# Third experts: sorted rows in 16 dense blocks with 39 masked units, and a packet of products ahead of their transposes

## The diff under test

The order is dense: no hash is rounded up to a block, so 2048 tokens fill 16 blocks. A block's two units take the experts of the hash of its first row. A hash can begin inside a block; seven extra units, one for each of hashes 1 to 7, run its second expert over the block in which it begins. Masks by row select what each of the 7 + 32 units adds. The second bias no longer goes into the results: the one-hot hashes are transposed and multiplied by the summed bias pairs on TensorE, and VectorE adds that to the residual. VectorE computes the blocks and masks after the indices. `rows2` is not filled at the start. GpSimd no longer sums the bias pairs, on which 40 of the 72 products before the second experts had waited; these are now 66. A packet of 50 bf16 products that nothing reads comes ahead of the transposes in `f2`, after the second of VectorE's weight copies.

```diff
-NZERO = 3
+NZERO = 2
...
-NBLK = (T * P + E * (P - 1)) // P
+NEXT = E - 1
+NU2 = NEXT + 2 * T
...
-            sp.dma_start(rows2.rearrange("(k p) d -> p k d", p=P), blank[:, :, :]).then_inc(sem("zeroed"), 16)
...
-            sp.dma_start(b2pair, A["L2_ffn_b2"].rearrange("(a e) d -> a e d", a=1).partition_broadcast(P)
-                         ).then_inc(sem("ld_b2"), 16)
+            sp.dma_start(b2a[:, :], A["L2_ffn_b2"]).then_inc(sem("ld_b2"), 16)
+            sp.dma_start(b2b[0:E - 1, :], A["L2_ffn_b2"][1:E, :]).then_inc(sem("ld_b2"), 16)
+            sp.dma_start(b2b[E - 1:E, :], A["L2_ffn_b2"][0:1, :]).then_inc(sem("ld_b2"), 16)
...
-            sorted_rows("f2", NBLK, rows2, srt2, outs2)
+            sorted_rows("f2", T, rows2, srt2, outs2)
...
-            pool.wait_ge(*at("ld_b2", 16))
-            pool.tensor_copy(b2first[:, :], b2pair[:, 0, :]).then_inc(sem("b2p"), 1)
-            pool.wait_ge(*at("b2p", 1))
-            for e in range(E):
-                pool.tensor_tensor(b2pair[:, e, :], b2pair[:, e, :], b2pair[:, e + 1, :] if e + 1 < E else b2first[:, :],
-                                   ALU.add).then_inc(sem("b2p"), 1)
...
+            def first2(n, e):
+                if n >= 2:
+                    pool.wait_ge(*at("f2_up", n - 1))
+                pool.tensor_tensor(wsel1[:, n % 2, :], w1_l2[:, e, :], one_bc, ALU.mult).then_inc(sem("f2_w1"), 1)
+            pool.wait_ge(*at("ld_w1_l2", 16))
+            for n in range(NEXT):
+                first2(n, (n + 2) % E)
             pool.wait_ge(*at("tabi", 1))
-            pool.wait_ge(*at("ld_w1_l2", 16))
-            for k in range(NBLK + 2):
-                if k < NBLK:
-                    first2(k, 0)
-                    first2(k, 1)
+            for k in range(T + 2):
+                if k < T:
+                    for a in range(2):
+                        first2(NEXT + 2 * k + a, pool.value_load(tabi[0:1, k, a:a + 1], min_val=0, max_val=E - 1))
                 if k >= 2:
-                    pool.wait_ge(*at("f2_y", 2 * (k - 1)))
+                    pool.wait_ge(*at("f2_y", NEXT + 2 * (k - 1)))
...
+                def up(n, s, k, first=False):
+                    pe.wait_ge(*at("f2_w1", n + 1))
+                    if not first:
+                        pe.wait_ge(*at("f2_h", n - 1))
                     for c in range(FC):
-                        r = mm(b4(a)[:, c, :], wsel1[:, a, c * P:(c + 1) * P],
-                               srtT[:, :].rearrange("p (k n) -> p k n", n=P)[:, k, :])
+                        r = mm(b4(s)[:, c, :], wsel1[:, s, c * P:(c + 1) * P], rows[:, k, :])
                     r.then_inc(sem("f2_up"), 1)
-                def down(k, a):
-                    pe.wait_ge(*at("f2_w2", 2 * k + a + 1))
-                    pe.wait_ge(*at("f2_h", 2 * k + a + 1))
-                    if later(k):
-                        pe.wait_ge(*at("f2_y", 2 * k + a - 1))
+                def down(n, s, first=False):
+                    pe.wait_ge(*at("f2_w2", n + 1))
+                    pe.wait_ge(*at("f2_h", n + 1))
+                    if not first:
+                        pe.wait_ge(*at("f2_y", n - 1))
                     for c in range(FC):
-                        x = mm(bank[4 + a][:, 0:D], hid2[:, a, c, :], wsel2[:, a, c, :], c == 0, c == FC - 1)
+                        x = mm(bank[4 + s][:, 0:D], hid2[:, s, c, :], wsel2[:, s, c, :], c == 0, c == FC - 1)
                     x.then_inc(sem("f2_dn"), 1)
-                up(0, 0)
-                up(0, 1)
-                down(0, 0)
-                with pe.Fori(1, NBLK) as k:
-                    up(k, 0)
-                    down(k - 1, 1)
-                    up(k, 1)
-                    down(k, 0)
-                down(NBLK - 1, 1)
...
-            for name, n, count in [("f1_idx", 3, 8), ("f1_idx", 4, 8), ("f1_gap", 1, 16)] + [
-                    ("b2p", e, 5) for e in range(1, E + 1)]:
+                for n in range(NEXT):
+                    up(n, n % 2, begun[n], n < 2)
+                    if n:
+                        down(n - 1, (n - 1) % 2, n < 3)
+                with pe.Fori(0, T) as k:
+                    up(2 * k + NEXT, 1, k)
+                    down(2 * k + NEXT - 1, 0)
+                    up(2 * k + NEXT + 1, 0, k)
+                    down(2 * k + NEXT, 1)
+                down(NU2 - 1, 0)
+            for name, n, count in [("f1_idx", 3, 8), ("f1_idx", 4, 8), ("f1_gap", 1, 50)]:
...
-            turn_rows("f2", srt2, NBLK)
-            pe.wait_ge(*at("f2_bte", 6))
+            pe.wait_ge(*at("f2_pre", 1))
+            for g in range(G):
+                for j in range(J):
+                    i = pe.transpose(b4(g if g < 3 else 5)[0:E, j, :], oh[:, 0, J * g + j, :], ident[:, :])
+                i.then_inc(sem("f2_ot"), 1)
+            pe.wait_ge(*at("f2_b2", 1))
+            for g in range(G):
+                pe.wait_ge(*at("f2_ote", g + 1))
+                for j in range(J):
+                    i = mm(b4(g if g < 3 else 5)[:, j, :], ohT[:, (J * g + j) * P:(J * g + j + 1) * P], b2a[:, :])
+                i.then_inc(sem("f2_bm"), 1)
+            pe.wait_ge(*at("exti", 1))
+            begun = [pe.value_load(exti[0:1, n:n + 1], min_val=0, max_val=T - 1) for n in range(NEXT)]
+            pe.wait_ge(*at("f2_w2", 2))
+            for _ in range(50):
+                mm(b4(3)[:, :, :], identb[:, :], onesb[:, :].unsqueeze(1).to_broadcast([P, 4, P]))
+            turn_rows("f2", srt2, T)
+            pe.wait_ge(*at("f2_bte", 4))
+            pe.wait_ge(*at("f2_bx", G))
...
+                act.wait_ge(*at("f2_ot", g + 1))
+                act.activation(ohT[:, J * g * P:J * (g + 1) * P], bank[g if g < 3 else 5][0:E, :], ACT.Copy
+                               ).then_inc(sem("f2_ote"), 1)
+            rows_turned("f2", T)
...
-            c(dve.tensor_tensor(cmp[:, :, 0:T], bc3(tot[:, :], [P, E, T], 2), bc3(thr[:, :], [P, E, T], 1), ALU.is_gt))
-            c(dve.tensor_reduce(nblk[:, 0, :], cmp[:, :, 0:T], AXX, ALU.add))
-            c(dve.tensor_tensor(cmp[:, :, 0:E], lowE[:, :, :], bc3(nblk[:, 0, :], [P, E, E], 1), ALU.mult))
-            c(dve.tensor_reduce(nblk[:, 1, :], cmp[:, :, 0:E], AXX, ALU.add))
-            c(dve.tensor_tensor(nblk[:, 2, :], nblk[:, 1, :], nblk[:, 0, :], ALU.add))
-            c(dve.tensor_scalar(nblk[:, 1, :], nblk[:, 1, :], float(P), None, ALU.mult))
-            c(dve.tensor_tensor(tA[:, :, :], tA[:, :, :], bc3(nblk[:, 1, :], [P, T, E], 1), ALU.add))
+            c(dve.tensor_tensor(cmp[:, :, 0:E], lowE[:, :, :], bc3(tot[:, :], [P, E, E], 1), ALU.mult))
+            c(dve.tensor_reduce(beg[:, 0, :], cmp[:, :, 0:E], AXX, ALU.add))
+            c(dve.tensor_tensor(tA[:, :, :], tA[:, :, :], bc3(beg[:, 0, :], [P, T, E], 1), ALU.add))
             chosen(c, 4)
             dve.tensor_copy(idx[:, :], gs[:, 4, :]).then_inc(sem("f2_idx"), 1)
-            c(dve.tensor_tensor(blkc[:, :, :], bc3(kio[:, 0:NBLK], [P, NBLK, E], 2),
-                                bc3(nblk[:, 2, :], [P, NBLK, E], 1), ALU.is_ge))
+            dve.wait_ge(*at("ld_b2", 48))
+            dve.tensor_tensor(b2a[:, :], b2a[:, :], b2b[:, :], ALU.add).then_inc(sem("f2_b2"), 1)
...
+            begins, row, first, hrow, hfirst, off, inv = [ext[:, n, :] for n in range(7)]
+            hash1, shape = kio[:, 1:E], [P, NEXT, E]
+            c(dve.tensor_tensor(cmp[:, 0:NEXT, 0:T], bc3(beg[:, 0, 1:E], [P, NEXT, T], 2),
+                                bc3(thr[:, :], [P, NEXT, T], 1), ALU.is_ge))
+            c(dve.tensor_reduce(begins, cmp[:, 0:NEXT, 0:T], AXX, ALU.add))
+            c(dve.tensor_scalar(row, begins, -1.0, None, ALU.add))
+            dve.tensor_copy(exti[:, :], row).then_inc(sem("exti"), 1)
...
+            c(dve.tensor_tensor(off, hrow, hash1, ALU.subtract))
+            c(dve.tensor_scalar(row, off, 1.0, None, ALU.is_equal))
+            c(dve.scalar_tensor_tensor(off, off, 0.0, row, ALU.is_equal, ALU.add))
+            c(dve.scalar_tensor_tensor(masks[:, 0:NEXT], inv, 0.0, off, ALU.is_equal, ALU.mult))
...
+            c(dve.memset(res2[:, :, :], 0.0))
+            for g in range(G):
+                dve.wait_ge(*at("f2_bm", g + 1))
+                dve.scalar_tensor_tensor(grp(X[:, :, :], g), b4(g if g < 3 else 5), 0.5, grp(X[:, :, :], g),
+                                         ALU.mult, ALU.add).then_inc(sem("f2_bx"), 1)
...
+            def second2(n, s, e, first=False):
+                if not first:
+                    dve.wait_ge(*at("f2_dn", n - 1))
+                copy_at(wsel2[:, s, :, :], w2_l2[:, e, :, :], 0.5).then_inc(sem("f2_w2"), 1)
+            def result2(n, s, k, mask):
+                dve.wait_ge(*at("f2_dn", n + 1))
+                wait_for(dve, "f2_y", n)
+                dve.scalar_tensor_tensor(res2[:, k, :], bank[4 + s][:, 0:D], mask, res2[:, k, :],
+                                         ALU.mult, ALU.add).then_inc(sem("f2_y"), 1)
+            counts = masks[:, NEXT:NU2].rearrange("p (k a) -> p k a", a=2)
```

(179 more changed lines are left out.)

## The program it belongs to

```python
x_flat = x.reshape(-1, d)                                   # 2048 x 128
h = jnp.mod(x_flat[:, :2].sum(axis=1).astype(jnp.int32), 8)
sel = jnp.stack([h, jnp.mod(h + 1, 8)], axis=1)
for e in range(8):                                          # W1e 128x512, W2e 512x128
    w = jnp.any(sel == e, axis=1) / 2
    y = jnp.maximum(x_flat @ W1e + b1e, 0.0) @ W2e + b2e
    acc = acc + w[:, None] * y
```

## Baseline

| | |
|---|---|
| time, median of 3 (lowest, highest) | 761.2 us (760.01, 761.37) |
| profiled execution: its time, its span | 761.36 us, 759.6 us |
| mean granted TensorE clock | 0.855 of full |
| busy: TensorE, VectorE, ScalarE, GpSimd | 77%, 56%, 37%, 29% |
| chain that ended last | TensorE 66%, VectorE 13%, ScalarE 7%, DMA 4%, DMA issue 3%, GpSimd 3% |

### Its profile

One profiled execution on the slowest core, in us unless ns is written; L12 is line 12 of the kernel. 1 busy time (PEld: TensorE's weight loads), 2 busy tenths in 40 slices (PEclk: granted clock), 3 DMA queues, 4 the chain that ended last, 5 costly groups with the idle time before them and its releaser, 6 DMA issues.

```text
span 759.6 us, 11737 instructions
## 1 busy us (share of the span) xinstructions
PE 585.5 (77%) x3611; PEld 402.8 (53%) x3611; DVE 425.7 (56%) x1177; ACT 281.1 (37%) x620; POOL 221.7 (29%) x226
## 2 busy tenths in 40 slices
PE   7826999952999669888699571069999277999997
PEld 5723777841455432333449441059999154555554
DVE  3216899966688762557712188105555666564443
ACT  6623454434566413333013220036666062322111
POOL 8101445332000040212543431728888200000000
PEclk9958999995699967889699855559999697999999
DMA  7859000024000000000520200130000200000000
GB/s 230 203 163 321 25 1 0 0 102 121 1 1 0 1 0 1 1 2 8 150 78 22 85 6 0 53 85 18 17 21 17 63 1 1 1 14 1 15 14 15
DMA packets 45762, 35.31 MB, mean 46 GB/s; under 512 B 4295, under 2 KB 39467, under 8 KB 45723
## 3 DMA queue, kind: packets, MB, share of 16 engines
q1 hardware_dynamic: 43451, 30.09, 14.0%
q0 software_dynamic: 2272, 4.72, 1.9%
HBM read 22.83 MB, written 11.97 MB: 46 GB/s over the span
## 4 chain that ended last, share of the span: by engine, by line
PE 66%; DVE 13%; ACT 7%; issue 4%; DMA 4%; SPq 3%; POOL 3%; POOLq 0%; ACTq 0%; DVEq 0%
PE bank L632 61%; PE bank L752 2%; POOL rows L540 2%; DVE st L1630 2%; SPq L396 1%; ACT R L1302 1%; DVE xr L1647 1%; DMA vwd<-R 1%; PE bank L730 1%; DVE work L1724 1%; DVE R L1889 1%; ACT work L1426 1%; DMA work<-outs 1%; DVE mv L1637 1%; DMA R<-rows 1%
## 5 line engine op out<-in xcount | busy, mean ns | idle before, releaser
L632 PE MATMUL bank<-m2T,work 128*128 128x128 f32 x752 | 102.5, 282 | 5.7 <-ACT accb L1473 4.6
L632 PEld LDWEIGHTS bank<-m2T,work 128*128 128x128 f32 x752 | 92.6, 194 | 13.6 <-issue 7.0
L632 PEld LDWEIGHTS bank<-R,work 128*128 128x128 f32 (+1 forms) x736 | 82.3, 184 | 18.6 <-issue 14.1
L632 PE MATMUL bank<-R,work 128*128 128x128 f32 (+2 forms) x736 | 89.0, 281 | 2.6 <-DVE X L1734 2.1
L632 PE MATMUL bank<-work,R 103*32 103x512 f32 (+1 forms) x320 | 84.3, 599 | 0.9 <-issue 0.9
L489 POOL TENSOR_TENSOR rstd<-ve,nhalf 128x4 f32<-128x4 f32 x28 | 29.3, 1063 | 176.1 <-DVE ve L1640 176.1
L1625 DVE TENSOR_SCALAR m2T<-R 128x512 f32 (+1 forms) x54 | 34.3, 636 | 81.8 <-PE bank L632 80.4
L632 PE MATMUL bank<-work,m1T 128*128 (+2 forms) x432 | 65.3, 296 | 1.3 <-ACT work L1493 1.3
L1540 ACT ACTIVATE work<-bank,b1T 128x128 f32<-128x128 f32 x184 | 52.6, 369 | 31.2 <-PE bank L632 31.2
L632 PEld LDWEIGHTS bank<-work,m1T 128*128 128x128 f32 x432 | 57.9, 197 | 3.2 <-ACT work L1493 1.9
L632 PE MATMUL bank<-R,grpque 32*128 32x308 f32 (+3 forms) x224 | 53.3, 496 | 8.2 <-ACT grpque L1368 4.0
(11 more groups left out here) (326 smaller groups left out, 968.0 us busy)
## 6 DMA issues: line engine op xcount, KB each, us to landing
R<-in_L_ffn_W SPq DMA_DIRECT2D x2, 2048.0 KB, 8.9
vwd<-R SPq DMA_DIRECT2D x4, 616.0 KB
R<-rows SPq DMA_DIRECT2D x9, 264.0 KB, 3.9
R<-vwd SPq DMA_DIRECT2D x4, 576.0 KB, 5.6
work<-outs SPq DMA_DIRECT2D x8, 256.0 KB, 3.9
R<-in_L_ffn_w SPq DMA_DIRECT2D x3, 512.0 KB
rows<-R SPq DMA_DIRECT2D x1, 1518.0 KB, 13.2
rows<-R SPq DMA_DIRECT2D x1, 1056.0 KB, 6.4
```

Of the source, the lines that this page charges most:

```text
L632: return pe.matmul(o, l, r, start=start, stop=stop)
```

## Measured

The changed kernel takes 739.89 us, median of four (729.43 to 743.64), where the kernel before, run beside it, takes 761.29 us (760.01 to 763.76). The profiled execution took 738.39 us, its span is 736.6 us (759.6 before), and the mean granted clock is 0.874 (0.855 before).

What follows compares the result with a forecast made beforehand. TensorE was taken to bound the third experts, with queued stores holding up the start. The sum was 761.2 - 12.6 - 1.8 - 2.5 - 1.3 - 6 = 737; the forecast was 737.5 us, range 731 to 744.

Steps and rivals of the forecast that it cites:

- Seven units fewer: Third experts: TensorE runs without a gap at about 1.8 us a unit, so 39 units instead of 46 save 12.6 us.
- The fill at the start: Start, SyncE's queue: without the rows2 fill the vwd stores land 4 to 7 us sooner, counted as 6.
- The full clock for the experts' start: Start of the third experts: the packet ends about when the rows land, so they begin at full clock, saving 1.8 us.
- Earlier index, fewer transposes, and these at the full clock: Ahead of the third experts: earlier index and 16 full-clock transposes instead of 24 give 2 to 3 us, summed as 2.5.
- Six products fewer ahead of the second experts: Ahead of the second experts: 72 products run on past the rows' landing; six fewer give 1.3 us.
- The four VectorE operations fewer: Ahead of the third experts' index: it comes four small VectorE operations earlier, 1 us, within the 2 to 3 us term.
- The way to slower that was named: Third experts: masked results make VectorE or ScalarE the limit at 2.5 us a unit, 764 us total; slower given 0.03.

Runs made afterwards that it cites:

- all eight runs of the changed kernel: The unaltered changed kernel: its first four runs (median 739.89 us) and four more beside the follow-up experiments (737.28 us); median of eight 738.05 us.
- the four traces without it: Traces without the fill of rows2: changed kernel, its repeat, 46 units again, no packet; the wait ended at 44.79 to 46.98 us.
- the first trace of the changed kernel: Profiled execution of the unaltered changed kernel in its first measurement beside the kernel before; it took 738.39 us, span 736.6 us.
- the first set: First four runs of the unaltered changed kernel, 739.89 us, beside the kernel before, 761.29 us.
- its second trace: Trace of the unaltered changed kernel measured once more as control beside the experiments; median of those four runs 737.28 us (731.85 to 742.01).

## Afterwards

### Why the prediction held

The prediction was 737.5 us, within 731 to 744; measured were 739.89 us, and 738.05 as the median of all eight runs of the changed kernel. The main cause of the gain is the number of units: past its first microseconds TensorE runs the third experts without a gap at 1.78 us a unit, and 39 instead of 46 took 12.5 us off. With the seven units put back alone the stretch grew from 71.50 to 83.97 us. The mechanism was forecast as it is, and most terms were a little too large. That the median of eight lies 0.6 us from the forecast is luck: the eight runs scatter over 14 us.

**Seven units fewer, 12.6 us.** Held, at 12.47. The unit time read from the busy stretch before (about 1.8 us) carried over: with masks, block numbers and the added VectorE work TensorE still ran 67.27 of the 71.50 us without a wait. The Trainium skill's page "FP8 and Floating Point Precision", in "TensorE Precision Notes", says that a true fp32 product takes four passes through the array; an estimate by it, eight products of 128 columns at 2.4 GHz, is 1.71 us a unit; the 1.78 measured lie 4% above it.

**The fill at the start, 6 us.** Held in kind, a little too large. The store of 1.5 MB that nothing needs any more stood in SyncE's queue ahead of the four stores for which ScalarE, VectorE and TensorE wait at the start. Without it the wait ended at 46.98 us and not at 52.12; with the fill alone put back it ended at 50.77, 4.9 us after the mean of the four traces without it. The median time with it was 742.33 against 737.28 us, though the single times of the two overlap.

**The full clock for the experts' start, 1.8 us.** This term of the sum was too large: with the packet alone left out the experts took 72.86 us against 71.50, so it is worth 1.36 us. At the full clock the up-products of the first two units take 2.05 us instead of 3.78, and TensorE then stands idle for 0.49 us until ScalarE's first ReLUs are done, a wait that the low clock had hidden. The packet did what it should to the clock, 1.00 where 0.50 had been, and in the first trace of the changed kernel it ended at 488.69 us with the first rows seen at 488.88. Against the kernel before, the clock gave less still: the stretch shrank by 13.44 us, 12.47 of them the units', which leaves 0.97. By the windows the low clock lasted some 0.8 us longer into the experts without the packet than before the change, which is those 0.4 us (an estimate from clocks of 0.92 and 0.68).

**Earlier index, fewer transposes, and these at the full clock, 2 to 3 us.** The sum held, one reason in it did not show. The four VectorE operations fewer gave 1.01 us. From the index to the experts' first product it took 31.92 us before and 29.99 to 30.80 after, 1.1 to 1.9 less, but 30.00 also with the packet left out. That gain is the loads': four of them bring the 16 blocks where six brought 23, and without the packet the last one landed 28.0 us after the index, against 29.9 before. Behind the last landing 2.0 us passed in both, so that 16 transposes for 24 showed nothing at the low clock. At the full clock it was 1.5 us, but in the three traces that show this the last load landed 28.5 to 29.3 us after the index, which took the 0.5 us back. Whether the packet delays the loads is open: one trace without it is no proof, and one of the four with it issued the first load as early.

**Six products fewer ahead of the second experts, 1.3 us.** Held: 18.40 us before, 17.1 in four of five traces after (15.94 in the first).

The measured terms, 13.4 for the experts, 4.9 for the fill, 1.0 for the index, 1.1 to 1.9 from there to the experts and 1.3 ahead of the second experts, make 21.7 to 22.5 us, for 24.2 forecast; the medians differ by 21.4 in the first set and by 23.2 if all eight runs are taken. In the first trace of the changed kernel the spans differ by 23.0 us with further entries that all but cancel, the largest of them 3.1 us gained ahead of the index and 2.9 lost behind the experts. The first is the clock's, since the same program did without it in its second trace. The second is the clock's too by the traces: behind the experts the changed program took from 169.0 to 171.9 us in five traces. Where it took 171.9, the clock stood at 0.50 from 15 to 20 us behind the last product, and two groups of ten products took 2.60 and 2.84 us; where it took 169.0 (the fill put back) the clock was 0.76 there, and each group took 1.72.

The way to slower that was named, 2.5 us a unit with VectorE or ScalarE as the limit, did not come about.

### What to carry to other kernels

Where one engine runs a stage without gaps, the count of its work items times its time for one is the price, and work put on the others to lower that count cost nothing here, as they stayed behind it. Look for stores and fills that a change makes needless at the other end of the program too: one that stands in a queue ahead of what three engines wait for held them up by 5 us here, more than the packet brought. A packet that raises the clock is worth what TensorE does next without waiting: here 1.4 us in the experts, where TensorE soon waited for ScalarE, and 0.5 behind the last rows, which did not reach the sum. And read a stretch in its parts: 30.00 us without the packet and 29.99 with it look like no effect, and are two that cancel.

### What the runs showed of the hardware

One program scatters, and for the most part with the granted clock. Eight runs of the changed kernel took 729.43 to 743.64 us, 1.9%, and the eight mean granted clocks run from 0.863 to 0.889, the quickest two having the highest (0.889 and 0.887) and the slowest two the lowest (0.865 and 0.863). In one stretch the same products after the same wait ran at 0.84 and 1.00 in one trace and at 0.50 in another, and the stretch took 3.1 us less. The Trainium skill's page "TensorE: Matmul & The Clock Gate" says in "What's actually happening" that the number of products that run at the low clock differs from run to run of one kernel; the two traces agree. So a difference of 2 us, as that between the kernels with and without the packet, is not to be read from medians of four but from the stretch itself, which stood at 71.50 us in three traces with it.
